# New order of the pieces in both layers of a two-layer post-norm decoder: first layer's side chains one half-step later, second layer's mixed row and product of probabilities at another place

**Profile.** How to read it: one execution, slowest core, us unless ns; L and a number is a source line. 1 busy time by engine, 2 the same in 40 slices (tenths; PEclk the granted TensorE clock), 3 DMA queues, 4 the chain that set the end, 5 groups by cost and what they waited for, 6 DMA issues and landing times.

```text
span 2070.0 us, 47661 instructions
## 1 busy us (share of the span) xinstructions
PE 1666.8 (81%) x13589; PEld 1265.3 (61%) x13590; DVE 1555.1 (75%) x4805; ACT 1242.7 (60%) x4663; POOL 1197.4 (58%) x1953
## 2 busy tenths in 40 slices
PE   3988988988987477888888888888888888588880
PEld 2777777777775455565665665666655666456660
DVE  1677777777776336888988888888889888566667
ACT  2666666666664236777777777777777777322220
POOL 2455655556554246666767667667667664246661
PEclk9999999999998678999999999999999999589995
DMA  6200000000000123000000000000000000011114
GB/s 193 59 11 13 14 12 12 14 10 14 15 11 8 49 54 107 9 15 10 15 14 8 14 13 10 14 12 11 14 9 15 14 6 7 21 40 50 48 45 123
DMA packets 76611, 58.51 MB, mean 28 GB/s; under 512 B 20928, under 2 KB 68192, under 8 KB 76256
## 3 DMA queue, kind: packets, MB, share of 16 engines
q1 hardware_dynamic: 55280, 33.11, 5.7%
q0 software_dynamic: 8448, 17.35, 3.7%
q10 hardware_dynamic: 12784, 6.94, 1.1%
HBM read 35.83 MB, written 19.44 MB: 27 GB/s over the span
## 4 chain that ended last, share of the span: by engine, by line
POOL 18%; issue 16%; PE 13%; DVE 11%; ACT 2%; DMA 1%; POOLq 0%; DVEq 0%; ACTq 0%; SPq 0%
POOL r_norm L719 7%; PE bank L1822 4%; PE bank L2231 3%; PE bank L2243 3%; POOL probs L733 3%; POOL lists L759 2%; DVE norm L1420 2%; POOL picked L711 2%; DVE x L1389 2%; ACT probs L976 2%; DVE probs L1472 1%; POOL d_rstd L699 1%; PE bank L2043 1%; POOL null_p L739 1%; POOL staged_x L748 1%
## 5 line engine op out<-in xcount | busy, mean ns | idle before, releaser
L976 ACT ACTIVATE probs<-probs,neg_top 128x130 f32<-128x130 f32 (+1 forms) x1024 | 397.8, 396 | 36.9 <-DVE neg_top L1480 28.1
L1822 PE MATMUL bank<-ident,probs 128*128 128x128 f32 x1624 | 270.5, 298 | 106.2 <-DVE probs L1472 32.0
L1822 PEld LDWEIGHTS bank<-ident,probs 128*128 128x128 f32 x1624 | 204.4, 155 | 201.5 <-issue 80.4
L719 POOL TENSOR_TENSOR r_norm<-norm,minus_half 128x16 f32<-128x16 f32 x64 | 188.4, 2944 | 109.2 <-DVE norm L1426 106.0
L1103 DVE COPY pT<-bank 128x512 f32<-128x512 f32 (+2 forms) x272 | 155.3, 571 | 118.9 <-PE bank L1822 118.0
L976 ACT ACTIVATION_READ_ACCUMULATOR probs<-probs,neg_top 128x1 f32 x1024 | 198.3, 194 | 0.0
L871 ACT ACTIVATE probs<-bank,neg_top 128x128 f32<-128x128 f32 x512 | 179.7, 370 | 0.0
L2043 PE MATMUL bank<-d_wkv,xT 128*128 128x512 f32 x256 | 161.3, 717 | 17.3 <-ACT xT L859 17.3
L859 ACT ACTIVATE pT<-bank 128x512 f32<-128x512 f32 x192 | 114.7, 597 | 82.5 <-PE bank L1822 82.3
L649 POOL TENSOR_TENSOR probs<-probs,inv_sum 128x512 f32<-128x512 f32 x128 | 133.1, 1040 | 41.7 <-DVE inv_sum L1129 40.8
L733 POOL TENSOR_TENSOR probs<-probs,inv_sum 128x512 f32<-128x512 f32 x128 | 131.6, 1049 | 22.8 <-DVE inv_sum L1505 22.8
(11 more groups left out here) (344 smaller groups left out, 5055.8 us busy)
## 6 DMA issues: line engine op xcount, KB each, us to landing
f_w<-in_L_ffn_W SPq DMA_DIRECT2D x32, 256.0 KB, 5.5
probs<-lists SPq DMA_DIRECT2D x72, 64.5 KB, 1.8
f_w<-results_of ACTq DMA_DIRECT2D x16, 256.0 KB, 3.8
ctx_in<-in_ctx SPq DMA_DIRECT2D x64, 48.0 KB, 1.7
xin<-in_x SPq DMA_DIRECT2D x32, 64.0 KB
rows_in<-t_b SPq DMA_DIRECT2D x1, 2048.0 KB, 12.4
xin<-X SPq DMA_DIRECT2D x32, 64.0 KB
t_b<-in_L_ffn_b SPq DMA_DIRECT2D x1, 2048.0 KB, 10.3
```

Source lines behind the costliest of these rows:

```text
L719: nc.gpsimd.tensor_tensor(r_norm[:, at], norm2[:, at], minus_half[:, at], ALU.pow).then_inc(r_norm_ready[w], 1)
L976: done = nc.scalar.activation(probs[:, unit % 2, k, first:], sims[:, unit % 2, k, first:], ACT.Exp, bias=neg_top[:, unit, k:k + 1], accum_ ...
L1822: return nc.tensor.transpose(out, src, ident[0:k, 0:k])
```

**Timings so far.**

| what | value |
|---|---|
| time, median of 3 (lowest to highest) | 2075.62 us (2075.02 to 2076.31) |
| profiled execution: its own time, its span | 2071.83 us, 2070.0 us |
| mean granted TensorE clock | 0.919 of full |
| TensorE matmul busy over the span | 1666.8 us (81%) |
| VectorE busy | 1555.1 us (75%) |
| ScalarE busy | 1242.7 us (60%) |
| GpSimd busy | 1197.4 us (58%) |

**Task.**

```python
# layer 0
x = layernorm(x + attn0(x))          # 16 heads of 64, own residual and layer norm inside
x = layernorm(x + cosine(x, ctx))    # v = x Wv + bv, t = ctx Wt + bt: dots(v, t) / (|v| |t|)
x = layernorm(x + moe0(x))           # 8 experts, two per token, at most 256 rows per expert and choice
# layer 1
x = layernorm(x + attn1(x))          # q, k of unit length, alibi, causal, two null keys per head
x = layernorm(x + xattn1(x, ctx))    # 16 heads of 8, keys and values from ctx
x = layernorm(x + moe1(x))           # 8 experts, two per token, no limit
```

**Modification.** It reorders the pieces within the half-steps of TensorE, VectorE, ScalarE and GpSimd, and the banks with them. In layer 0, the work of the side chain from vT to the cosines moves from the sequence one behind to the one two behind, the router logits from two to three behind, the choice from three to four, the placing from four to five; the loop has one half-step more. The context's turn moves into the same half-step as its use, and x1's turn to nearly the end of TensorE's half-step. In layer 1, VectorE's `mixed` and its `aggregate` move later, `k_turned(h(0), 1)` earlier; GpSimd's `normalise_probs(h(0), 1)` moves ahead of `keep` and of the MIXED root; TensorE's `k1` product moves behind the turns of P10 and P11. No operation is added or dropped in the body of a half-step. The places of VectorE's `a_choose` and `a_list_rows` pieces are cut from the diff below (they move by one sequence and spread anew among the others).

```diff
@@ -416,12 +416,12 @@
 
 
         SETUP = BankUse([0] * BANKS, ["wvT", "wtT", "b1T"], 1)
-        A_ORDER = [(4, "O1", -1), (0, "xT", 1), (2, "tT", 0), (5, "cT", 1), (0, "qk0", 1),
-                   (4, "S10", 0), (2, "S11", 0), (7, "Y", -1), (6, "v0", 0), (5, "C", -4), (0, "qk2", 1), (7, "P00", 0),
-                   (1, "P01", 0), (3, "qk3", 1), (7, "tnr", -1), (1, "qk1", 1), (5, "x2T", -2),
-                   (4, "O0", 0), (6, "x1T", -1), (7, "v1", 0), (2, "vT", -1), (3, "tn", 0), (4, "P10", 0),
-                   (5, "P11", 0), (3, "D", -1), (7, "L", -2), (6, "S00", 1), (1, "S01", 1)]
-        AQ = Skewed(SETUP.after, A_ORDER, 2, -4)
+        A_ORDER = [(0, "xT", 1), (4, "O1", -1), (2, "vT", -2), (0, "qk0", 1), (4, "S10", 0), (2, "S11", 0),
+                   (3, "D", -2), (7, "Y", -1), (1, "cT", 0), (5, "v0", 0), (1, "tT", 0), (6, "C", -5), (7, "qk2", 1),
+                   (5, "P00", 0), (4, "P01", 0), (6, "qk3", 1), (1, "tnr", -1), (2, "O0", 0), (3, "qk1", 1), (1, "v1", 0),
+                   (3, "tn", 0), (4, "P10", 0), (5, "P11", 0), (2, "x1T", -1), (0, "L", -3), (6, "S00", 1), (1, "S01", 1),
+                   (3, "x2T", -2)]
+        AQ = Skewed(SETUP.after, A_ORDER, 2, -5)
 
         F0_ORDER = ["T0", "T1"]
         for e in range(E):
@@ -434,7 +434,7 @@
                    (4, "q0", 1), (2, "vx", 0), (0, "Z", -2), (1, "q1", 1), (7, "x4T", -1),
                    (5, "v0", 0), (0, "P00", 0), (6, "P01", 0), (4, "kx", 0), (1, "cT", 1), (2, "qx", -1),
                    (7, "v1", 0), (3, "O0", 0), (5, "X00", -1), (4, "X01", -1), (3, "C", -3), (7, "X10", -1), (6, "X11", -1),
-                   (5, "x5T", -2), (2, "xT", 2), (2, "k1", 2), (0, "P10", 0), (5, "L", -2), (4, "P11", 0),
+                   (5, "x5T", -2), (2, "xT", 2), (0, "P10", 0), (5, "L", -2), (4, "P11", 0), (2, "k1", 2),
                    (0, "qT0", 1), (4, "O1", 0), (7, "N", 1), (6, "k0", 2), (1, "XP00", -1), (3, "kT0", 1),
                    (7, "XP01", -1), (5, "kT1", 1)]
         DQ = Skewed(NULLS.after, D_ORDER, 3, -3)
@@ -675,16 +675,16 @@
             def a_half(h):
                 a_biases(h(0))
                 a_normalise_probs(h(0), 0, 0)
-                a_rsqrt(h(-2), BACK)
+                x1_norm_of_v(h(-2))
                 a_normalise_probs(h(0), 0, 1)
                 a_rsqrt(h(-1), FRONT)
-                a_keep(h(-2))
                 a_normalise_probs(h(0), 1, 0)
                 a_rsqrt(h(-1), MIDDLE)
                 a_normalise_probs(h(0), 1, 1)
+                a_rsqrt(h(-2), BACK)
+                a_keep(h(-2))
                 ctx_norm(h(0))
-                x1_norm_of_v(h(-1))
-                a_spread_rows(h(-4))
+                a_spread_rows(h(-5))
 
             AQ.run(pool, a_half)
 
@@ -772,9 +772,9 @@
                 d_rsqrt(h(-2), BACK)
                 unit_length(h(1), 0)
                 inverse_norms(h(1), "q")
+                normalise_probs(h(0), 1)
+                keep(h(-2))
                 d_rsqrt(h(3), MIXED)
-                keep(h(-2))
-                normalise_probs(h(0), 1)
                 null_probs(h(0), 0)
                 null_probs(h(0), 1)
                 spread_rows(h(-3))
@@ -927,24 +927,24 @@
             def a_half(h):
                 a_qk_copy(h(0), 2)
                 a_x_turned(h(1))
+                route_exp(h(-4))
+                x1_side(h(-2))
+                a_exps(h(0), 0, 0)
+                a_exps(h(0), 0, 1)
+                a_ctx_turned(h(0))
+                a_exps(h(0), 1, 0)
+                a_v_copy(h(0))
                 ctx_side(h(0))
-                route_exp(h(-3))
-                a_exps(h(0), 0, 0)
-                a_ctx_turned(h(1))
-                a_exps(h(0), 0, 1)
+                a_exps(h(0), 1, 1)
+                a_p_copy(h(0), 0)
                 a_qk_copy(h(1), 0)
-                a_v_copy(h(0))
-                a_exps(h(0), 1, 0)
-                a_p_copy(h(0), 0)
-                a_exps(h(0), 1, 1)
                 a_qk_copy(h(1), 3)
                 ctx_norm_row(h(-1))
+                a_o_copy(h(0))
                 a_qk_copy(h(1), 1)
+                a_p_copy(h(0), 1)
+                x1_turned(h(-1))
                 x2_turned(h(-2))
-                a_o_copy(h(0))
-                x1_turned(h(-1))
-                x1_side(h(-1))
-                a_p_copy(h(0), 1)
 
             act.wait_ge(c_weights, 16 * 8)
             AQ.run(act, a_half)
@@ -1262,44 +1262,44 @@
 
             def a_half(h):
                 a_maxima(h(0), 0, 0)
...
                 a_maxima(h(0), 0, 1)
...
                 a_o_copy(h(-1))
+                a_maxima(h(0), 1, 0)
...
+                a_inverse(h(0), 0, 0)
+                a_maxima(h(0), 1, 1)
...
+                x1_norm2(h(-2))
...
+                a_inverse(h(0), 0, 1)
...
+                a_project(h(-1))
...
                 cosine_norms(h(-2))
...
-                a_inverse(h(0), 0, 0)
...
+                a_inverse(h(0), 1, 0)
...
                 cosines(h(-2))
...
-                a_maxima(h(0), 1, 0)
...
-                a_inverse(h(0), 0, 1)
-                a_maxima(h(0), 1, 1)
...
-                a_project(h(-1))
...
-                x2_norm(h(-2))
...
-                a_inverse(h(0), 1, 0)
...
                 a_p_copy(h(0), 0)
                 y_norm(h(-1))
...
                 a_inverse(h(0), 1, 1)
...
                 x1_norm(h(-1))
...
                 a_v_copy(h(0))
+                x2_norm(h(-2))
                 ctx_norm2(h(0))
                 a_p_copy(h(0), 1)
...
-                x1_norm2(h(-1))
-                a_route_logits(h(-2))
+                a_route_logits(h(-3))
                 ctx_norm_columns(h(0))
 
 
@@ -1608,14 +1608,14 @@
                 choose(h(-3), 2)
                 null_p_copy(h(-1))
                 x_inverse(h(-2))
+                k_turned(h(0), 1)
                 maxima(h(0), 0)
                 choose(h(-3), 3)
+                p_copy(h(-2), 3)
                 summed(h(1), 0)
-                p_copy(h(-2), 3)
                 summed(h(1), 1)
                 choose(h(-3), 4)
                 squared_norms(h(1), "k")
-                k_turned(h(0), 1)
                 choose(h(-3), 5)
                 inverse(h(0), 0)
                 project(h(-1))
@@ -1636,9 +1636,7 @@
                 summed(h(1), 3)
                 p_copy(h(0), 0)
                 squared_norms(h(1), "q")
-                mixed(h(3))
                 maxima(h(0), 1)
-                aggregate(h(3), MIXED)
                 x5_norm(h(-2))
                 v_copy(h(0))
                 o_copy(h(0))
@@ -1650,9 +1648,11 @@
                 list_rows(h(-3), 1)
                 unit_length(h(1), 2)
                 list_rows(h(-3), 2)
+                mixed(h(3))
                 p_copy(h(0), 1)
                 clipped(h(-1), 1, 0)
                 clipped(h(-1), 1, 1)
+                aggregate(h(3), MIXED)
                 list_rows(h(-3), 3)
                 x_maxima(h(-1), 1)
                 list_rows(h(-3), 4)
@@ -1947,32 +1947,32 @@
             places = staged(places)
 
             def a_half(h):
+                a_x_turn(h(1))
                 a_outputs(h(-1), 1)
-                a_x_turn(h(1))
-                ctx_side(h(0))
-                a_ctx_turn(h(1))
+                x1_side(h(-2))
                 a_qk(h(1), 0)
                 a_scores(h(0), 1)
+                dots(h(-2))
                 a_project(h(-1))
+                a_ctx_turn(h(0))
                 a_v(h(0), 0)
-                places(h(-4), AQ, a_chosen, SOFTMAX + CHOOSING)
+                ctx_side(h(0))
+                places(h(-5), AQ, a_chosen, SOFTMAX + CHOOSING)
                 a_qk(h(1), 2)
                 a_p_turn(h(0), 0, 0)
                 a_p_turn(h(0), 0, 1)
                 a_qk(h(1), 3)
                 ctx_norm_row(h(-1))
+                a_outputs(h(0), 0)
                 a_qk(h(1), 1)
-                x2_turn(h(-2))
-                a_outputs(h(0), 0)
-                x1_turn(h(-1))
                 a_v(h(0), 1)
-                x1_side(h(-1))
                 ctx_norm2(h(0))
                 a_p_turn(h(0), 1, 0)
                 a_p_turn(h(0), 1, 1)
-                dots(h(-1))
-                a_route(h(-2))
+                x1_turn(h(-1))
+                a_route(h(-3))
                 a_scores(h(1), 0)
+                x2_turn(h(-2))
 
             AQ.run(pe, a_half)
 
@@ -2181,10 +2181,10 @@
                 x_scores(h(-1), 1)
                 x5_turn(h(-2))
                 x_turn(h(2))
-                qkv(h(2), "k", 1)
                 p_turn(h(0), 1, 0)
                 d_route(h(-2))
                 p_turn(h(0), 1, 1)
+                qkv(h(2), "k", 1)
                 qk_turn(h(1), "q", 0)
                 outputs(h(0), 1)
                 nulls(h(1))
```

More of the change, by code:

```diff
@@ L1264, in a_half @@
                 a_maxima(h(0), 0, 0)
-                a_choose(h(-3), 0)
+                a_choose(h(-4), 0)
                 a_maxima(h(0), 0, 1)
-                a_choose(h(-3), 1)
```

(51 more changed lines are left out.)

**Outcome.** The edit saved 2.3% of the run time.

The changed kernel takes 2029.08 us (median of 4, 2027.9 to 2030.1), the kernel before 2075.97 us beside it. The ratio is 0.9774, with an interval of 0.9757 to 0.9791: 46.9 us less. (The profiled execution before took 2071.83 us, 4.1 us less than the median, so that the two traces differ by less than the medians.)

The account below looks back on a forecast made before the run. TensorE was taken to bound layer 0, and TensorE and VectorE, waiting for each other, layer 1 less clearly. Savings of 45 - 5 + 16 = 56 us from 2075.6 gave 2020 us, 8 times in 10 between 1988 and 2055.

Parts of the forecast that it names:

- Layer 0: 45 us from 1.4 us in a half-step: Layer 0's loop: 1.4 us saved of TensorE's 1.73 us idle in each of 32 half-steps, about 45 us.
- the bank of P01: Layer 0: qk1's wait of 0.45 us per half-step for a bank VectorE frees too late should go; another bank is used.
- The tail: 5 us: End of layer 0's loop: one thin half-step more, estimated to cost 5 us.
- Layer 1: 16 us forecast: Layer 1's loop: half a microsecond net saved in each of 32 half-steps, 16 us.
- moving the mixed row: Layer 1: placing product waits 1.18 us for the bank VectorE's copy of O0 frees; that copy comes about 1 us earlier.
- the early k_turned: Layer 1, VectorE: placed ahead of the maxima, it delays the exponentials and the keys' norms somewhat; no separate size.
- The other side: Either loop: VectorE's order delays maxima and row sums; TensorE held 0.6 us more per half-step than saved; 2095 us; slower 0.08.

**Why the prediction was right on the whole, and wrong on layer 1.**

The forecast was 2020 us, with a range of 1988 to 2055 us; the time is 2029.1 us, 46.9 us less than before (2075.97 us beside it) instead of 56 us. The forecast was a sum of three terms: 45 us gained in the loop of layer 0, 5 us given back in its tail, 16 us gained in layer 1. The first two came out in size, the first in part by luck, and the third is wrong.

**The main cause.** The gain is made in layer 0. TensorE sets the pace there, and in each half-step it stood before the turn of x1 for VectorE's x1 norm, 1.28 us. The change puts the turn later, and the wait is gone. With layer 0 in the new order alone the kernel took 2029.5 us, within the noise of the whole change (2029.1 us); with layer 1 in the new order alone it took 2073.0 us, a ratio of 0.9999 (0.9984 to 1.0014). With the old order of all engines and only x1's turn freed of its wait (it turned a constant, so that x1 was left out of the cosines), the kernel took 2023.6 us, and the half-step of layer 0 fell from 19.30 to 17.94 us; the change has 17.84 us.

**Layer 0: 45 us from 1.4 us in a half-step.** Right in size: 19.30 less 17.84 is 1.46 us. It is made up otherwise than forecast. The forecast took 1.73 us of waits as gone and 0.3 us as coming back. The three waits of 1.28 (for x1), 0.45 (for the bank that VectorE's copy of the probabilities P01 frees) and 0.17 us (for y) all went, and waits of 0.53 us for vT and 0.5 us for the turned probabilities came. TensorE's idle time in a half-step at full clock fell by only 0.84 us, from 1.90 to 1.06 us. The other 0.6 us was in the matmuls' busy time, which fell from 17.40 to 16.77 us with the same products; the sum of their records fell by only 0.25 us, so that they mostly overlap more. The forecast had no such term, and that it nearly made up for the new waits is luck. The Trainium skill, Perfetto Trace Analysis, "Tensor Engine Instruction (MATMUL, LD_WEIGHTS)", says that the profiler works out the end of a matmul and doesn't observe it; that fits busy time that shrinks without less work. The forecast counted the bank of P01 with its 0.45 us. With only x1's turn freed, that wait was still there at 0.45 us, and the half-step was only 0.10 us longer than with the change: all that the change does in layer 0 besides x1's turn paid 0.10 us net. What that bank is worth by itself was not measured.

**The tail: 5 us.** By the first product of the last output projection of layer 0 the trace is 45.0 us ahead (615.6 us against 660.6 us), by its last product, behind a stretch at the lower clock, 46.4 us (617.3 us against 663.7 us), and by the first q product of layer 1 42.0 us. So 3.0 to 4.4 us were given back. In the middle of the loop, 3.1 us of the lead are one fall of the clock that only the old order had there.

**Layer 1: 16 us forecast, none measured.** This is the step that failed. It said that moving the mixed row (VectorE's weighted sum of a token's two expert rows) behind the copy of O0, the first half of the attention output, saves TensorE up to 1 us at the placing product, which waited 1.18 us for that copy, that the early k_turned (VectorE's copy of the turned keys) costs something, and that half a microsecond is left. Both sides were larger. With layer 0 new and of layer 1's change only the moves of the mixed row, its aggregate and GpSimd's pieces, the kernel took 1990.2 us, 39 us less than without them. The product k1 behind the turns of P10 and P11 (the probabilities of the second unit of heads) then cost 20.4 us (2010.7 us), the early k_turned 16.8 us (2007.0 us), both together 38.8 us. The forecast didn't count k1's move at all. With it TensorE reaches P10 sooner and waits 0.96 us there for GpSimd's product of probabilities; with the early k_turned, the second q product waits 0.51 us for biased scores.

**What was not looked at: the granted clock.** The row of layer 1 read for the forecast (1150 to 1250 us) had 0.91 for it. The forecast took waits at full clock and added them up. But the mixed row's move gained nothing at full clock: half-steps there took 29.97 us without it and 30.07 us with it. The gain is all in half-steps in which the clock fell. TensorE was at 1.2 GHz for 37.6 us of 700 us instead of 95.6 us, and each of these microseconds lengthened the loop by 0.06 us instead of 0.37 us. The whole change has 93.8 us. The cost of k1's move goes with the clock too: nearly every half-step had a fall and took 30.7 to 30.9 us, the two without one 30.09 and 30.20 us. The early k_turned costs 0.6 us at full clock: 30.68 us instead of 30.07 us.

**The other side.** The forecast's way to a slower kernel was that new waits for probabilities hold TensorE by 0.6 us more in a half-step than is saved. That didn't happen in layer 0. In layer 1 the new waits, for biased scores and probabilities, and the falls of the clock that go with them ate the gain, and no more.

What stays open: why the clock falls in one half-step and not in the next, which TensorE's busy time ahead of it does not tell; why a fall costs so much less with the mixed row moved; and which of the pieces moved with the mixed row is needed. The 2.5 us by which the medians of the kernel before differ between the groups of runs aren't explained either.

**What to carry to other kernels.**

Where one engine sets the pace and stands at the same piece in each step, give that piece a later place on that engine. Here the gain was about the length of the wait (1.36 us for 1.28 us), and a longer tail costs a few microseconds once. A reordering of several engines should be timed part by part: here one part of layer 1 was worth 39 us and two others cost as much, and the sum looked like no effect. Where the granted clock is below 1 in the stage, judge an order by the time at the lower clock as well as by its waits, and price that time by half-steps with and without a fall instead of by half of it.

**What the runs showed of the hardware.**

- The granted clock of TensorE fell in a loop in which TensorE was busy for 85 of 100 us and none of its waits was over 1.4 us. In layer 0, busy for 90 to 94 of 100 us, it stayed at 1.00 between 130 and 580 us after, and fell once before. It took only its two levels, 1.2 and 2.4 GHz, as the Trainium skill, TensorE: Matmul & The Clock Gate, "What's actually happening", says.
- The falls locked to the loop: with the order of before, three half-steps in four had one (31.2, 32.3, 30.0, 32.8 us, and again), and with the mixed row moved and k1 behind P10 nearly each one had, at an even 30.72 us.
- A microsecond at the lower clock cost 0.46 us in layer 0 (22.42 us instead of 19.30 us for 6.8 us at 1.2 GHz), 0.37 us in layer 1 with the old order, and 0.06 us there with the mixed row moved.
- In that last kernel TensorE was busy for 8.44 of 10 us ahead of a fall, and for 8.44 of 10 us in the same part of a half-step without one.
- The busy time of the same products differed by 0.6 us in a half-step of layer 0 between two orders, at full clock in both (17.40 and 16.77 us).
